# Two attention layers on one core: chunk 2's x is loaded beside its context, and VectorE takes the previous slot's dense jobs ahead of the maxima

## The diff under test

There are two independent edits. Chunk 2's `x_in` load moves, in SP's program, from slot -2 to slot -6, directly behind the load of its context; the other chunks keep their place. And in DVE's loop `projected(s - 1)`, which reads the dense jobs of the slot in front, moves from behind `norms(s)` to the head of the slot, ahead of `take_top` and `norms`. One line is added ahead of DVE's code, so its lines are one higher afterwards.

```diff
                     if c >= 2:
                         sp.wait_ge(s_done["ctx_t"], c - 1)
                         sp.dma_start(ctx_in[c % 2][:], ctx_d[c]).then_inc(s_ctx_in[c % 2], 16)
+                    if c == 2:
+                        sp.dma_start(x_in[c][:], x_d[c]).then_inc(s_x_in[c], 16)
...
                 for c in due(-26, s, IN):
-                    if c >= 2:
-                        if c >= 3:
-                            sp.wait_ge(s_x1, TILES * (c - 2))
+                    if c >= 3:
+                        sp.wait_ge(s_x1, TILES * (c - 2))
                         sp.dma_start(x_in[c % 3][:], x_d[c]).then_inc(s_x_in[c % 3], 16)
...
             for s in ALL:
+                projected(s - 1)
                 if s + 3 in UNIT:
                     take_top(UNIT[s + 3])
                 norms(s)
-                projected(s - 1)
```

## What the kernel has to compute

```python
# layer 0
qkv = _ln(x, g1, be1) @ w_qkv + b_qkv            # q, k_self, v_self
ckv = context @ w_ckv + b_ckv                    # k_ctx, v_ctx
scores = einsum(q, concat(k_self, k_ctx)) * scale   # causal over k_self, all of k_ctx
x = x + softmax(scores) @ concat(v_self, v_ctx)
hdn = gelu(_ln(_ln(x, g2, be2), gf, bf) @ w1 + b1)
x = x + (hdn @ w2 + b2)
# layer 1
Q = _layer_norm(x) @ wq.T + bq;  K = context @ wk.T + bk;  V = context @ wv.T + bv
scores = where(key_mask == 0, -1e9, Q K / sqrt(8))
out = (softmax(scores) @ V) @ wo.T + bo + x
```

## Where the time went without the edit

| | |
|---|---|
| median of 3 runs | 455.7 us (455.4 to 456.06) |
| profiled execution | 452.7 us, its span 450.9 us |
| PE busy | 379.4 us (84%), 8885 matmuls |
| DVE busy | 294.8 us (65%), 738 instructions |
| ACT busy | 262.4 us (58%) |
| POOL busy | 139.9 us (31%) |
| mean granted PE clock | 0.93 of full speed |
| chain that ended last | PE 49%, DVE 20%, ACT 10%, issue 8%, POOL 7%, DMA 5% |

### Its profile

The page is one execution under the profiler, slowest core; times in us unless marked ns, Lnnn a source line. Parts: engine busy times, 40 slices in busy tenths (PEclk is TensorE's granted clock), DMA queues, the critical chain, the costliest instruction groups (busy, mean ns, idle before and its releaser), DMA issues.

```text
span 450.9 us, 20290 instructions
## 1 busy us (share of the span) xinstructions
PE 379.4 (84%) x8885; PEld 275.3 (61%) x8885; DVE 294.8 (65%) x738; ACT 262.4 (58%) x459; POOL 139.9 (31%) x207
## 2 busy tenths in 40 slices
PE   3668497999698999899989999999898989685775
PEld 2336365666466676767667676667676677553664
DVE  5436458466956996689577966798389549716232
ACT  2467261765385768556775686477656765453452
POOL 7100245114620552046113621264047106302000
PEclk9957887799999999999999999999999999898568
DMA  6652404422253234332433343233411300131101
GB/s 189 206 169 84 108 30 133 135 63 86 87 151 108 102 81 147 103 119 68 136 98 125 98 119 107 76 113 93 127 47 64 109 1 28 52 92 48 51 3 47
DMA packets 43512, 42.88 MB, mean 95 GB/s; under 512 B 4745, under 2 KB 35929, under 8 KB 43425
## 3 DMA queue, kind: packets, MB, share of 16 engines
q1 hardware_dynamic: 41972, 39.87, 29.3%
q0 software_dynamic: 624, 1.26, 1.1%
q10 hardware_dynamic: 828, 0.46, 0.3%
HBM read 23.65 MB, written 17.83 MB: 92 GB/s over the span
## 4 chain that ended last, share of the span: by engine, by line
PE 49%; DVE 20%; ACT 10%; issue 8%; POOL 7%; DMA 5%; ACTq 1%; SPq 1%; DVEq 0%; POOLq 0%
PE dense L692 12%; PE dense L715 7%; DVE top L1014 6%; PE mixed L878 3%; PE key L848 3%; PE key L839 3%; PE dense L697 3%; PE mixed L886 3%; ACT probs L526 2%; DMA k_stack<-scratch_k 2%; PE side L911 2%; PE query L806 2%; PE query L798 2%; DVE k_part L1004 2%; ACT L526 2%
## 5 line engine op out<-in xcount | busy, mean ns | idle before, releaser
L1014 DVE TENSOR_REDUCE top<-query 128x8 f32<-128x1024 f32 (+1 forms) x96 | 117.1, 1220 | 54.8 <-PE query L806 38.3
L526 ACT ACTIVATE probs<-key 128x1024 f32<-128x1024 f32 x96 | 98.3, 1024 | 78.2 <-PE key L848 53.8
L465 POOL TENSOR_TENSOR top<-top 128x8 bf16<-128x8 f32 (+1 forms) x96 | 20.4, 214 | 170.9 <-DVE top L1014 169.6
L458 POOL TENSOR_TENSOR rstd_x<-var_eps_x,half 128x4 f32<-128x4 f32 x24 | 24.5, 1020 | 96.0 <-DVE var_eps_x L976 96.0
L848 PE MATMUL key<-top_row,spread 48*64 48x128 bf16 x1536 | 49.0, 227 | 4.0 <-ACT top_row L531 3.8
L878 PE MATMUL mixed<-probs,v 128*32 128x128 f32 x1024 | 42.1, 283 | 0.0
L839 PE MATMUL key<-q_stack,k_stack 48*64 48x128 f16 x1024 | 40.3, 221 | 0.0
L547 ACT COPY o_t<-mixed 128x256 f32<-128x256 f32 x96 | 35.4, 368 | 7.9 <-PE mixed L886 5.7
L848 PEld LDWEIGHTS key<-top_row,spread 48*64 48x64 bf16 x1536 | 33.9, 110 | 6.5 <-ACT probs L526 5.4
L692 PE MATMUL dense<-normed_ft,w 128*128 128x512 f32 x64 | 31.7, 619 | 5.2 <-ACT normed_ft L567 5.1
L715 PE MATMUL dense<-w,hidden 128*128 128x128 f32 x256 | 31.9, 279 | 2.8 <-DVE x L1047 2.2
(11 more groups left out here) (120 smaller groups left out, 782.0 us busy)
## 6 DMA issues: line engine op xcount, KB each, us to landing
k_stack<-scratch_k SPq DMA_DIRECT2D x64, 96.0 KB, 2.2
q_stack<-scratch_q SPq DMA_DIRECT2D x64, 96.0 KB
scratch_k<-k_part SPq DMA_DIRECT2D x8, 512.0 KB, 2.8
scratch_k<-k_part SPq DMA_DIRECT2D x16, 256.0 KB, 2.5
scratch_q<-q_part SPq DMA_DIRECT2D x16, 256.0 KB, 2.7
k_stack<-scratch_k SPq DMA_DIRECT2D x64, 48.0 KB
x_in<-in_x SPq DMA_DIRECT2D x8, 256.0 KB, 4.6
scratch_q<-q_part SPq DMA_DIRECT2D x16, 128.0 KB, 2.3
```

The costliest lines, as they stand in the source:

```text
L526: nc.scalar.activation(probs[u.number % 2][:].rearrange("p h q -> p (h q)"), key[:].rearrange("p h x -> p (h x)"), ACT.Exp, scale=SCALE).t ...
L1014: nc.vector.tensor_reduce(maxima, query[:].rearrange("p h x -> p (h x)").rearrange("p (a k) -> p a k", a=w), AX_X, ALU.max, negate=True).t ...
```

## Forecast, written ahead of the run

Bound by PE's stall for chunk 2's x and slow clock behind it, then by PE and DVE taking turns. Edit 1 -8.2 and edit 2 -3.2 make -11.4 us, from the 455.7 median to 444.3, said as 444.5; range 441 to 449.

## On the chip

Faster: a run takes 3.1% less time than it did.

| | before | after |
|---|---|---|
| median | 455.6 us (454.4 to 456.1, 4 runs) | 442.1 us (438.3 to 443.3, 4 runs) |
| profiled execution, its span | 452.7, 450.9 us | 438.3, 436.0 us |
| PE, DVE, ACT, POOL busy | 379.4, 294.8, 262.4, 139.9 us | 372.3, 294.7, 262.4, 140.0 us |

The ratio is 0.969, 95% interval 0.963 to 0.976. Later, beside other runs, the same kernel came to 440.7 us against 456.7 (ratio 0.964, 0.958 to 0.970; two of its six runs, 444.4 and 444.5 us, count as slow and stay out of the ratio). Forecast were 444.5 us, in a range of 441 to 449, so -11.1 where -13.5 was measured. Only PE's busy time fell, by 7.1 us, and no instruction of PE was removed: the same 8885 matmuls ran at a higher mean granted clock, 0.945 against 0.930.

What follows compares the result with a forecast made beforehand.

Steps and rivals of the forecast that it cites:

- Edit 1, -8.2: Chunk 2's x load: DVE's wait goes, PE gains 5.8 us, the clock 2.2 and 0.2; -8.2 us in all.
- The clock's 2.2: Slot 3 at full clock takes 3.0 us in place of 5.17, 2.2 us more, if PE no longer stands.
- Rivals A: Chunk 2's pause: only the stall goes, the clock falls anyway, the 2.4 us stay; 446.9 us; chance 13%.
- E: The x load does not help, something else held PE at 48.5; only edit 2 is left, 452.5 us; chance 4%.
- the other six waits: DVE's other waits for x loads: counted as nothing, since the chain goes over PE, Gelu block and DVE.
- Edit 2, slots 4 and 5: Middle period: PE's waits of 0.45 and 0.55 us for adds go; maxima 1.35 us later but covered; PE 1.0 ahead.
- rival D: Slower: DVE stands for ACT before maxima and PE for the maxima, 4.4 us per period; 469.5 us; chance 4%.
- Slots 6 and 7: Low parts and `out` use DVE's idle time before maxima; DVE stands 0.3 us for ACT; lead 1.1 to 1.2.
- The value job, "only 0.6 reaches PE": Slot 9: the 0.60 us job stands before x1's norm, so of the 1.2 us lead only 0.6 reaches PE.
- The other periods: Periods outside the four full ones: from slot 0 +0.5 us, from slot 12 0, from slots 72 and 84 together -0.7.
- The tail, -0.6: `out`, between norm and maxima, moves into DVE's idle 1.19 us ahead of that norm: -0.6 us.
- rival C: The whole lead arrives, 1.2 us per full period, and earlier low-part stores shorten the way to the stacks; 441.9 us; chance 10%.

Runs made afterwards that it cites:

- after again: The changed kernel run once more, unchanged, as anchor for the two runs beside it: 440.7 us, ratio 0.964 to before.
- the kernel with the five products: Before, with five unread matrix products on PE in the pause of slot 2, x load still late: 452.3 us, ratio 0.9945.
- the kernel with the six products: After, with six unread matrix products on PE in its pauses of chunk 7: 436.9 us, ratio to before 0.958.

## Afterwards

### Why the prediction was right, and where not

- **Edit 1, -8.2.** Right, in the sum and in its terms. The wait of DVE is gone, PE does not stand, slot 4 comes 8.3 us earlier in one profile of after and 7.2 in the other. The kernel with this edit alone gained 8.9. The clock's 2.2 were 2.4, shown by the products in the pause. Rivals A (the clock falls anyway) and E (the load doesn't help) fell. That the other six waits cost nothing was shown too.
- **Edit 2, slots 4 and 5.** Mechanism right, size wrong. The late maxima were covered, as forecast, and rival D's wait did not come. But I read the price of PE's two waits off their list, 0.45 + 0.55 = 1.0; they cost 1.33.
- **Slots 6 and 7.** The 0.1 to 0.2 us that I added for low parts and `out` had no value at the end of the period: with the adds ahead they give nothing. In slot 7 DVE did not stand 0.3 us for ACT. PE was ahead by 1.7 us there for a moment and gave 0.4 back in slot 8, waiting 0.35 for the maxima of slot 7. The wait for `k1`, which I had not listed, changes nothing in the sum, since its going was worth nothing either.
- **The value job, "only 0.6 reaches PE".** This step failed. The chain behind the norm was right: POOL's split comes 3.9 us after the norm's end in before and after (208.00 + 1.86 to 213.76; 197.91 to 201.80). But I took the norm's 1.86 us for work. 0.75 of it was DVE blocked by POOL's instruction, which was in the trace: the same four instructions take 1.11 in the earlier trace rows. So the value job was free and the whole lead arrived. The four full periods gained 0.65, 1.46, 1.24 and 1.37, 4.7 us in all against 2.4.
- **The other periods.** In the one from slot 0 the value job did cost 0.6 ahead of slot 10: PE stood 2.29 us for the maxima there and 1.68 before. What of it reached the end can't be told from the clock's part in the first stretch. The next, p1, gained 0.3 (forecast 0) in profiles where the clock stayed up, the two from slots 72 and 84 together 0.2 to 0.6 (forecast 0.7).
- **The tail, -0.6.** It came and was lost again. `out` does run in the pause, and PE's wait behind the `x2_t` transposes falls. Before, then after:

```profile
411.75 0.50 PE L817 MATMUL query<-k_stack,q_stack 49*64 49x64 f16 x32 [1.07 <-DVE top L1014]
```
```profile
398.75 0.64 PE L818 MATMUL query<-k_stack,q_stack 49*64 49x64 f16 x32 [0.15 <-DVE top L1015]
```

From the start of these transposes to the scores it was 411.75 - 410.02 = 1.73 us, and is 398.75 - 397.62 = 1.13: the 0.60 of the forecast. Behind it a wait stands that I had not counted: with q1's low part ahead of the maxima DVE waits 1.70 us for ACT, and PE 1.83 us for DVE:

```profile
402.37 0.75 DVE L1005 SCALAR_TENSOR_TENSOR q_part<-dense,cols,q_part 128x512 f16<-128x512 f32 x1 [1.70 <-ACT q_part L565]
```
```profile
404.31 0.45 PE L818 MATMUL query<-k_stack,q_stack 49*64 49x64 f16 x32 [1.83 <-DVE top L1015]
```

To these scores it is 6.69 us from the same transposes in after and 6.94 in after again, against 6.36 in before (`x2_t` at 410.02, scores at 416.38), so the lead of 0.6 is gone and 0.3 to 0.6 more. The last stretch as a whole, 53.9 and 55.7 against 54.0, can't be compared to that accuracy: the w1 products in it ran in 4.07 us in before and in 6.38 and 5.39 in the two profiles of after, by the clock.

So the largest known part of the forecast's error of 2.4 us is edit 2's periods, 2.3 us too small; against it stands the tail, 0.6 too good. The ends of the span vary by more than the rest, so a closer account isn't to be had, and that the sum missed by so little is in part luck. The number nearest to the measured one was rival C's, 441.9, which I had given 10%. Half of its reason holds (the whole lead arrives), the other half (earlier stores) doesn't: without the low parts ahead the time is the same.

Open: why p2 gains 1.3 us with the adds alone and 0.65 with everything ahead; when the clock falls in p1 and in the tail and when not, with the same work and the same waits; and what of the spread of single runs (435.8 to 444.5 in after again) is the clock's. Clock and waits were seen in profiles of single executions only.

### What to carry to other kernels

Of a long list of waits only those count whose time the bound engine pays: here one of 6.4 us was worth 8, and six with 11.7 us together nothing. When instructions change places, look first at what the bound engine waits for, and move just that (two adds of 0.33 us gave all of the 1.3 us per period). An instruction much longer than its twins elsewhere can hide a wait; here it did, and 0.6 us of work put in front of it was free. And before a stretch of two profiles is compared, look at the granted clock in both: the same code had a period of 41.1 us in one and of 42.6 in another.

### What was not expected of the hardware

- A float32 norm of 128x128 on DVE takes 333 ns alone, but when it began inside POOL's low part of k1 it ended only with that one: 681, 1092 and 1103 ns in three kernels, each within 0.1 us of the end of POOL's. No wait is shown, just a longer instruction. The first instruction of another norm in after did the same behind POOL's mask instruction: 761 ns, from 190.12 to 190.88, against POOL's end at 190.80.
- PE's price of a wait was 0.16 to 0.17 us above the listed idle time, twice.
- The granted clock did not follow the length of PE's pause alone. In after the 1.2 GHz level followed a pause of 2.26 us that ended at 376.45, and held for some 10 us; one of 3.10 us in the kernel with the five products was followed by 1.00. In p1, behind waits of 1.2 and 1.1 us, it fell in the kernel with the six products and not in after.
